# Three visits in place of five for the weighted sums of a softmax attention step

## The edit

The list `WEIGH_AT` has three entries in place of five. The sums of block 7 are issued after the scores of block 3 (index 6 of `TILES`) in place of after `k` (index 4), together with those of block 6; the sums of block 5 after the scores of blocks 1 and 0 (index 9) in place of after block 2 (index 8), together with those of blocks 3 and 4. The order of the sums among themselves, of the fills, and the tiles and buffers are as before.

```diff
-WEIGH_AT = {1: [(1, 2), (1, 1), (1, 0)], 4: [(0, 7)], 6: [(0, 6)], 8: [(0, 5)], 9: [(0, 3), (0, 4)]}
+WEIGH_AT = {1: [(1, 2), (1, 1), (1, 0)], 6: [(0, 7), (0, 6)], 9: [(0, 5), (0, 3), (0, 4)]}
```

## The computation

```python
k = jnp.einsum('ahe,bce->bach', W_K, x)
q = jnp.einsum('ahe,bce->bach', W_Q, x)
v = jnp.einsum('ahe,bce->bach', W_V, x)
scores = jnp.einsum('bach,baCh->bacC', k, q)
masked = jnp.tril(scores) - 10000000000.0 * (1.0 - mask)
attn = jax.nn.softmax(masked / np.sqrt(d_head), axis=-1)
z = jnp.einsum('bach,bacC->baCh', v, attn)
out = jnp.einsum('ef,bcf->bce', W_O, z_flat)
```

## The kernel as it stood

| What | Value |
|---|---|
| Median of 3 runs | 631.27 us (629.94 to 635.75) |
| The profiled execution's own time | 627.93 us |
| Its span | 626.1 us |
| TensorE matmul busy in the span | 574.5 us (92%) |
| VectorE busy | 434.6 us (69%) |
| ScalarE busy | 443.5 us (71%) |
| GpSimd busy | 137.8 us (22%) |
| Weighted sums (L224), matmuls | 768, 141.9 us busy |
| Scores (L209), three groups of 384 matmuls | 74.1, 66.6 and 66.5 us busy |
| TensorE clock over the span, granted | 0.986 of full |

### One profiled run, no edit

One profiled execution on the slowest core, in us unless ns is written; L12 is line 12 of the kernel. 1 busy time (PEld: TensorE's weight loads), 2 busy tenths in 40 slices (PEclk: granted clock), 3 DMA queues, 4 the chain that ended last, 5 costly groups with the idle time before them and its releaser, 6 DMA issues. The chain is left out here.

```text
span 626.1 us, 12127 instructions
## 1 busy us (share of the span) xinstructions
PE 574.5 (92%) x4427; PEld 344.6 (55%) x4427; DVE 434.6 (69%) x1233; ACT 443.5 (71%) x790; POOL 137.8 (22%) x318
## 2 busy tenths in 40 slices
PE   5799999999999999999998898799889999997894
PEld 4565666566555665566554697434333333375784
DVE  3667766776677667767776277675775867697787
ACT  4678787878788777878786333598899999933341
POOL 0011111111111112111211225113783333320001
PEclk9799999999999999999999998999999999999998
DMA  5000000000000000000000310200000000000000
GB/s 205 0 3 1 1 1 2 2 2 1 0 2 2 1 2 1 2 1 1 1 2 2 104 62 0 70 1 1 2 3 1 1 1 3 2 2 2 17 18 35
DMA packets 4587, 8.68 MB, mean 14 GB/s; under 512 B 912, under 2 KB 2992, under 8 KB 4400
## 3 DMA queue, kind: packets, MB, share of 16 engines
q1 hardware_dynamic: 4528, 7.90, 3.8%
HBM read 6.85 MB, written 1.05 MB: 13 GB/s over the span
## 5 line engine op out<-in xcount | busy, mean ns | idle before, releaser
L298 ACT ACTIVATE a_e<-a_e,a_min 128x1024 f32<-128x1024 f32 (+7 forms) x256 | 195.4, 765 | 36.2 <-DVE a_min L356 35.4
L356 DVE CUSTOM_DVE_ANT_0 a_e<-psum,a_masks 128x1024 f32<-128x1024 f32 (+7 forms) x256 | 179.9, 754 | 39.8 <-PE psum L209 39.8
L1003 ACT ACTIVATE z_t<-psum 128x1024 f32<-128x1024 f32 x144 | 136.4, 1035 | 15.3 <-PE psum L833 14.4
L224 PE MATMUL psum<-a_e,a_vs 128*64 128x512 f32 (+3 forms) x768 | 141.9, 497 | 5.1 <-POOL a_vs L421 4.2
L421 POOL TENSOR_TENSOR a_vs<-a_v,a_rec 128x128 f32<-128x128 f32 x128 | 52.1, 407 | 298.1 <-DVE a_rec L364 207.8
L224 PEld LDWEIGHTS psum<-a_e,a_vs 128*64 128x64 f32 x768 | 47.4, 136 | 80.6 <-issue 43.2
L928 PE MATMUL psum<-z_t,m_v 128*32 128x512 f32 (+3 forms) x832 | 76.9, 469 | 4.4 <-DVE z_t L1175 2.9
L209 PE MATMUL psum<-a_qh,a_kh 64*128 64x384 f32 (+3 forms) x384 | 74.1, 381 | 4.3 <-DVE a_min L356 4.3
L209 PE MATMUL psum<-a_qh,a_kl 64*128 64x384 f32 (+3 forms) x384 | 66.6, 341 | 0.0
L209 PE MATMUL psum<-a_ql,a_kh 64*128 64x384 f32 (+3 forms) x384 | 66.5, 341 | 0.0
L209 PEld LDWEIGHTS psum<-a_qh,a_kh 64*128 64x128 f32 x384 | 36.4, 185 | 40.6 <-DVE a_min L356 23.5
(11 more groups left out here) (172 smaller groups left out, 815.0 us busy)
## 6 DMA issues: line engine op xcount, KB each, us to landing
z_t<-in_x_t SPq DMA_DIRECT2D x2, 512.0 KB, 5.0
m_work<-in_x_rows SPq DMA_DIRECT2D x2, 512.0 KB, 6.0
m_choice<-in_choices SPq DMA_DIRECT2D x1, 1024.0 KB, 8.1
z_t<-in_w SPq DMA_DIRECT2D x2, 512.0 KB
out<-z_t SPq DMA_DIRECT2D x4, 256.0 KB, 2.1
z_t<-in_w_kq SPq DMA_DIRECT2D x1, 896.0 KB, 8.1
z_t<-in_w_v SPq DMA_DIRECT2D x1, 512.0 KB, 4.9
wo<-in_w_o SPq DMA_DIRECT2D x1, 512.0 KB, 8.8
```

The source lines that it names most:

```text
L224: m = pe.matmul(z_acc[h * DH0:(h + 1) * DH0, c0:c1], v_scaled[i][:, h, :], e[h][i][:, c0:c1], start=(PLACE[i] == 0), stop=True, skip_group ...
L298: nc.scalar.activation(e[h][i][:, :], e[h][i][:, :], ACT.Exp, bias=row_min[:, h, i:i + 1], scale=-1.0, accum_out=row_sum[:, h, i:i + 1]).t ...
L356: nc.vector.tensor_tensor_reduce(e[h][i][:, :], scored(s, what, i, h), masks[:, T - w:T], 1.0, LARGEST, ALU.add, ALU.min, row_min[:, h, i: ...
L1003: nc.scalar.activation(a[n % RING1][:, 2 * pair:2 * pair + 2, 0:width_of(t)], slot_of(s, t, pair), ACT.Sigmoid, scale=4.0 * DH1 ** -0.5).t ...
```

## On the chip

The kernel now needs 2.8% more time.

The changed kernel takes 649.61 us (median of 4 runs, 648.24 to 649.77) beside 631.62 us for the kernel before on the same chip (4 runs): the ratio is 1.028, with a 95% interval of 1.024 to 1.033, so it is 18 us slower. Its traced execution has a span of 648.0 us.

What follows compares the result with a forecast made beforehand. A hole in nearly full TensorE's queue was taken to cost time only if it delays the serial minimum-exponential loop. 15 x 1.1 = 16.5 us, a little more for the second hole, less 2 or 3 us: 646 us, range 635 to 654.

Steps and rivals of the forecast that it cites:

- the visit between k and the scores of block 5: Block 7's weighted sums, 1.86 us on TensorE, claimed to fill the wait until VectorE has written q's low half at 154.52.
- a hole of 1.2 us: After the change TensorE reaches the scores of block 5 at about 153.4 and stands until about 154.6.
- the scores of block 4 would start 1.1 us later: Start near 160.1 in place of 158.98; VectorE's minima, ScalarE's exponentials and the next step move by 1.1 us.
- the second hole: Block 5's sums, moved behind the last scores, leave a hole of about half a microsecond, mostly off the serial loop.
- the loop of minima and exponentials: Serial loop beside TensorE: minimum, exponential, next step's minimum; a hole in TensorE's queue costs time only if it delays this.
- The 16.5 us for the first hole: Loss from the wait for q's low half: fifteen steps that project q and k, 1.1 us each.
- The 2 or 3 us to be won from fewer switches: Gain subtracted from the loss, for fewer switches and fewer waits for scaled values.
- The rival: TensorE's work limits; two visits fewer in 16 steps, 0.3 us each, return 10 us: 622 us; faster by over 1%, 0.08.

## Review

### Why the prediction was right in its sum, and where it was not

The main cause of the loss: the sums of block 7 had filled TensorE's wait for the low half of q. Taken out of that place, they leave TensorE standing about 1.23 us in each of the 15 steps that project q and k. They now stand behind the scores of block 5, which need the tile that held q, and TensorE takes its matmuls in order: in one step of the changed kernel the sums could have started at 163.08, when their scaled values were ready, and started at 166.45. With only these sums moved, the step grew by 1.03 of the 1.47 us and the kernel took 645.97 us (ratio 1.017). Five dead matmuls of 1.29 us (their results are overwritten), put between k and the scores of block 5, cost nothing in the changed kernel (step 22.17 us both times) and 1.00 us a step in the kernel before, where block 7's sums still stand there. The rest of the loss is a second hole: with only the sums of block 5 moved, TensorE stood 0.51 us ahead of the scores of blocks 1 and 0, and the step grew by 0.40 us.

Point by point:

- That the visit between k and the scores of block 5 filled a wait, and that a hole of 1.2 us would open there, was right: 1.23 us, ended by VectorE's write of q's low half.
- That the scores of block 4 would start 1.1 us later, and VectorE's minimum and ScalarE's exponentials with them, was right: 1.08 us more, counted from the start of q's low half. (Two readings on the way were slightly low, which does not move the sum: the visit of block 7's sums took 1.87 us, not 1.86, and the scores of blocks 5 and 3 took 2.08 us, not 2.0.)
- That the second hole of about half a microsecond, ahead of the scores of blocks 1 and 0, would lie "mostly off that loop" was wrong, and with it the picture that the loop of minima and exponentials, and not TensorE's queue, sets the pace and has room for a hole. The hole is 0.51 us as forecast, but 0.40 us of it came through: with only the sums of block 5 moved, the scores of block 4 were on time (VectorE waited 0.43 us for them, as before) and the step still grew from 20.70 to 21.10 us. The reason: TensorE's queue had no slack to take up a hole, as its waits in 14 steps of the kernel before sum to 0.9 us; the next step's first scores came 0.41 us later, and VectorE's first minimum waited 0.28 us for them.
- The 16.5 us for the first hole (15 x 1.1) were 15 x 1.03 = 15.5 us by its steps. The 2 or 3 us to be won from fewer switches are in the rows, and a little larger. Up to the next scores, the sums of blocks 7 and 6 take 3.37 us as one visit and took 1.87 + 1.66 = 3.53 us as two; those of blocks 5, 3 and 4 take 3.38 us and took 1.44 + 2.09 = 3.53 us. That is 0.16 + 0.15 = 0.31 us a step, 4.6 us in 15 steps. The account of a step closes with it: holes of 1.23 + 0.51 us less 0.31 us are 1.43 us, and the step grew by 1.47 us. What in a visit takes those 0.15 us no run shows; waits for scaled values were only 0.6 us in 14 steps of the kernel before.
- Not forecast was a gain in the last step. It projects no q and k, so there block 7's sums had no work ahead of them and waited 2.89 us for their scaled values; moved behind the scores of blocks 5 and 3 they find them ready. The last step fell from 18.98 to 17.17 us, and by more against an execution whose clock fell there (21.60 us).

So the forecast of 646 us for a measured 649.6 came out near because the missed cost, 15 x 0.40 = 6 us for the second hole, was partly offset by the missed gain of the last step, 1.8 us in the traces. That these two offset each other is luck; the size of the first hole is not. (15.5 + 6.0 - 1.8 = 19.7 us by the traces, 18.0 us between the timed medians; the kernel before scattered from 629.94 to 635.75 us there.) The rival, that TensorE's work is the limit and two visits fewer at 0.3 us each would give back 10 us, fell: no run shows 0.3 us for a visit, the rows show about 0.15, and the two holes of 1.23 + 0.51 us outweigh them. But its premise was right for the kernel before: TensorE hardly waited there, so a hole in its queue lengthens the step.

One time seems not to fit. By its steps the second hole costs 15 x 0.40 = 6 us; moved alone, block 5's sums cost 2.5 us between medians (636.59 and 634.11 us). The granted clocks account for most of the gap. In both kernels the runs with a lower mean granted clock of TensorE took longer, and the two did not run at the same clocks: the ten runs with block 5's sums moved were granted 0.975 to 0.991, the 13 runs of the kernel before on the same chip 0.970 to 0.978. Compared at the five clocks that both were granted, with runs of the kernel before on a second chip too, block 5's move costs 5.9 us (0.975), 5.7 (0.980), 7.0 (0.983), 4.9 (0.985) and 6.7 us (0.986), 6.0 us in the mean. That rests on one or two runs of the moved kernel at each clock, and above 0.978 on runs of the kernel before on that second chip alone; why it was granted less on the first stays open.

### What to carry to other kernels

In an in-order queue a short piece of work between two dependent ones can be what fills a wait, and the profile of the tuned kernel doesn't show the wait, because it is filled. Before grouping such work, look at what the instruction behind it needs, and when that is ready without it: here, in one step of the kernel before, q's low half ended at 154.52 and TensorE would have been there at about 153.4. And when an engine is busy for 49.8 of 50 us, count every hole at nearly its whole length (here 1.03 of 1.24 and 0.40 of 0.51 us came through), also one that the dependency loop seems to have room for. Where a timed difference disagrees with the step lengths of the traces, compare runs at like granted clocks first (here 2.5 us between medians, 6.0 us at like clocks).

### What the runs showed of the hardware

In the last step of the attention TensorE stands idle for 2.9 us, waiting for block 7's scaled values, in the kernels that keep block 7's sums in their old place. In one trace of the kernel before, its granted clock fell to half there (0.50, the level of 1.2 GHz); in another it stayed at 1.00 through the same wait (2.90 and 2.89 us). The sums behind it took 3.68 and 1.94 us. Of the four traces with this wait, three show the fall. The Trainium skill says in "TensorE: Matmul & The Clock Gate", section "What's actually happening", that the default state is throttled and activity releases the throttle, with the two levels of 1.2 and 2.4 GHz; the trace agrees, 0.50 after the idle time, when the next matmuls ran, and 1.00 again from 344 us on, with TensorE busy. In the changed kernel the longest idle time of its last step is 1.35 us, and the clock stayed at 1.00; the last step was 17.16 to 17.26 us in all four traces that have block 7's sums moved:

```profile
358.06 0.44 PE L209 MATMUL psum<-a_qh,a_kh 64*128 64x384 f32 x2 [1.35 <-DVE a_min L356]
```
